# Grouping the work beside the offset convolution: two pixel groups and four taps at every second step, three weight rows in three banks

## The chip, the cores and the metric

The kernel runs on 8 cores of one Trainium2 chip. Every core does two images of a batch of 16, without talking to the others. The metric is the device time in microseconds (us) of the slowest core. Three runs of the kernel before took 548.54, 551.54 and 551.53 us, median 551.53.

## The reference, cut to what matters

Two residual blocks, each on a group-normalised input of shape 128 channels x 56 x 56 per image:

```
x = x + L0(_gn(x), ...)    # 3x3 grouped conv, 1x1 convs, nine per-pixel tap weights, attention over two branches
x = x + L1(_gn(x), ...)    # deformable 3x3 conv, then group norm and relu

# in L0
k = relu(bn(conv(x, ke_w, 8 groups, 3x3)))
w = conv(relu(bn(conv(stack(x, k), em1_w))), em2_w) + em2_bias;  w = gn(w)
v = bn(conv(x, c1_w))
y = relu(bn(sum over 9 taps of shifted(v) * w[tap]))
out = y * a[0] + k * a[1]             # a from a small softmax of mean(y + k)

# in L1
offset = conv(x, offset_w, 3x3) + offset_b        # 18 channels: dy, dx of nine taps
out = sum over taps of deform_w[tap] @ bilinear(x at pixel + tap + offset)
out = relu(group_norm(out))
```

## The kernel before, in words

A core works through one list of stages, `ORDER_OF_WORK`, made by `work_order()`. Each engine walks the same list and issues what its part of a stage is, so the list sets the order on every engine at once. SP (the DMA queue) has an order of its own, written out: for image 0 it stores the ten pixel groups (`store_pixels`, L843), moves the offsets of round 0 (`move_offsets`, L834), loads the sources of band 0 (`load_sources`, L858), moves the offsets of round 1, and goes on with the sources of the next bands. `bank_uses()` goes through the list too and gives each use one of the eight PSUM banks; on TensorE, a use waits (`bank_free`) until the reader of that bank's previous use is done.

The stretch in question comes when image 0 enters L1 while image 1 is still in L0:

- **Offset steps** `("off", 0, i, t)`: `CHUNKS` = 7 chunks of 8 rows are done in two rounds (four chunks, then three), nine taps each: 18 steps, u = 0 to 17. A step is four (or three) fp32 matmuls of 128x32 by 128x448 (L1754) that go to four column quarters of the array, into bank 4 (round 0) or 5 (round 1). After u = 8 and u = 17 stands `off_split`, which cuts the offsets into three bf16 parts: ScalarE L1082, VectorE L1467, ScalarE L1086, VectorE L786.
- **Pixels** `("pixels", 0, k)`, k = 0 to 9: four transposes each (L1798) of 128 columns, bank 6 for all; ScalarE reads the bank (L1091), SP stores it. These are the sources that the deformable convolution gathers from.
- **Tap weights of image 1**, three parts of three taps: `rows` (TensorE L1674, into banks 7, 6, 7), `weights` (VectorE L1333, then ScalarE's copy L1043) and `w_low` (VectorE L1343). The diagonals that `rows` reads come from VectorE and ScalarE (L1037).
- **Taps of image 1**, chunks 0 to 2 (`EARLY` = 3): 27 taps, each two fp32r matmuls of 448 columns (L1725, L1726) into bank u % 4 and one product on VectorE (L1367); twice in a chunk VectorE adds a pair (L1373), and GpSimd adds six products in a chunk to `y_im` (L941). `y_relu` (ScalarE L1058) waits for the chunk's last sum. Tap 0 needs weight part 0, tap 1 part 1, and tap 2 part 2. The list `early` holds the 27 taps and two y_relu, 29 items, item 18 being y_relu of chunk 0.

Before, step 3, 4 and 5 each carry one part of the weights, steps 6 to 17 two or three items of `early` each, and steps 3 to 12 one pixel group each. Behind step 17 the deformable convolution of image 0 begins: `hats` (TensorE L1815, banks 0 to 3), ScalarE's distances (L1123), hat and cut (L1127, L1133), VectorE's product (L1497), and one band later the samples (L1771) and the convolution (L1782); taps of image 1 lie beside it as well. The first hats need banks 0 and 1 (last used by taps 24 and 25) and the moved offsets of chunk 1.

Of the kernel before, what the change touches and what calls it, by code (L numbers as in the profile page):

```python
# [75 lines left out]
PIX_GROUPS = HW // PIX_ROWS * TSTEP  # L76
# [78 lines left out]
def hats_at(g, t):  # L155

    if g == BANDS or t == TAPS:
        return []
    q = g * TAPS + t
    first = [q] if q % (TILES * TAPS) == 0 else []  # L160
    return first + ([q + 1] if (q + 1) % (TILES * TAPS) else [])
# [32 lines left out]

EARLY = 3
BESIDE_OFF = 3
TAPS_AT = BESIDE_OFF + 3
ROW_BANKS = ((7, 3, 6), (7, 6, 7))
BY_PE = (1, 3, 5)
FINISH = CHUNKS  # L200

# [19 lines left out]
def work_order():  # L221
# [6 lines left out]
    out = [("x_stats", 0), ("x_mean", 0), ("x_scale", 0), ("x_norm", 0), ("x_stats", 1), ("x_mean", 1), ("x_scale", 1),  # L228
           ("keep_clock", 10)]
# [60 lines left out]
    steps = len(OFF_ROUNDS) * TAPS  # L290
    for u in range(steps):
        i, t = divmod(u, TAPS)
        out += [("off", 0, i, t)]
        if u == 0:
            out += [("em2", 1, last), ("w_stats", 1, last), ("w_moments", 1)]
        elif u == 1:
            out += [("w_mean", 1), ("w_var", 1)]
        elif u == 2:
            out += [("w_scale", 1), *[("diag", 1, p) for p in range(3)]]
        elif u < TAPS_AT:  # L300
            out += [("rows", 1, u - BESIDE_OFF), ("weights", 1, u - BESIDE_OFF), ("w_low", 1, u - BESIDE_OFF)]
        else:
            beside_off = steps - TAPS_AT
            v = u - TAPS_AT
            out += early[v * len(early) // beside_off:(v + 1) * len(early) // beside_off]
        if BESIDE_OFF <= u < BESIDE_OFF + PIX_GROUPS:
            out += [("pixels", 0, u - BESIDE_OFF)]
        if t == TAPS - 1:
            out += [("off_split", 0, i)]

# [49 lines left out]

NORM_PIECES = 2
ORDER_OF_WORK = work_order()
ORDER_PLACE = {stage: i for i, stage in enumerate(ORDER_OF_WORK)}
SMALLS = ("x_mean", "w_mean", "rows", "hidden", "logits", "x1_mean", "d_mean", "far")
# [5 lines left out]
def bank_uses():  # L370

    places, latest, taken, held = {}, {}, {}, set()
    beside_deform = [0]

    def take(use, *banks):
        before = []
        for b in banks:
            if latest.get(b) is not None and latest[b] not in before:
                before.append(latest[b])
            latest[b] = use  # L380
            taken[b] = len(places)
        places[use] = banks, before

    def side(s):
        i, beside_deform[0] = beside_deform[0], beside_deform[0] + 1
        return 6 + i % 2

    def ring(use):


        done = CHUNKS - EARLY
        banks = (4, 5)
        if use[0] == "sample":
            banks += (6,) if done <= step < done + 3 or step > done + 4 else ()
            banks += (7,) if done <= step < done + 3 or step > done + 6 else ()
        b = min((b for b in banks if b not in held), key=lambda b: taken.get(b, -1))
        take(use, b)
        return b
    step = None
    for stage, *at in ORDER_OF_WORK:  # L400
        if stage in SMALLS:
            take((stage, *at), ROW_BANKS[at[0]][at[1]] if stage == "rows" else 7)
        elif stage == "x1_mm":
            take((stage, *at), BY_PE.index(at[1]))
        elif stage == "ke" and at[2] == 0:
            take(("ke", *at[:2]), at[1] % 2 if at[0] == 0 else 0)
        elif stage == "c1":
            take(("c1", *at), 2 if at[0] == 0 else 4)
        elif stage == "em1":
            take(("em1", *at), 4 + at[1] % 2 if at[0] == 0 else 4)  # L410
        elif stage == "em2":
            take(("em2", *at), *{(0, CHUNKS - 1): (1, 5), }.get(tuple(at), (6, 3)))
        elif stage == "tap":
            n, c, p = at
            u = c * TAPS + p
            if n == 0:
                take(("tap", n, u), (1, 2, 5)[u % 3])
            else:
                take(("tap", n, u), u % 4 if step is None else side(step))
        elif stage == "pixels":  # L420
            take((stage, *at), 6)
        elif stage == "off" and at[2] == 0:
            take(("off", *at[:2]), 4 + at[1] if at[0] == 0 else 7)
        elif stage == "step":
            step, t = at
            for q in hats_at(step, t):
                take(("hats", q), 2 * (q % 2), 2 * (q % 2) + 1)
            for use in RING[step][t]:
                if use[0] == "sample":
                    ring(use)  # L430
            for i, p, taps in CONV_WORK[step][t]:
                if taps[0] == 0:
                    held.add(ring(("conv", i, p)))
                if taps[-1] == TAPS - 1:
                    b = places["conv", i, p][0][0]
                    held.discard(b)
                    taken[b] = len(places)
    return places


BANKS = bank_uses()


# [1553 lines left out]
```

## Time and profile before

| | us |
|---|---|
| runs | 548.54, 551.54, 551.53 (median 551.53) |
| profiled execution | 549.62 |
| its span on the slowest core (core 3) | 547.8 |
| spans of the eight cores | 545.1 to 547.8 |
| TensorE matmul busy | 478.9 (87%) |
| VectorE busy | 327.1 (60%) |
| ScalarE busy | 355.2 (65%) |
| GpSimd busy | 115.0 (21%) |

All busy times are of core 3 within its span. PE is TensorE, DVE is VectorE, ACT is ScalarE, POOL is GpSimd and SP is the DMA queue's engine. The shares are means over stages with quite different limits, so what a change is worth must be read from its own stretch, here 166 to 242 us of the span. The mean granted clock of TensorE over the span is 0.964 to 0.972 on the eight cores, where 1.00 is 2.4 GHz.

### The profile page before, as it was taken

How to read it: one execution, taken by the hardware profiler on the slowest of the kernel's cores; microseconds unless marked ns; L12 is line 12 of the kernel's file. 1: busy time of each engine (PE TensorE's matmuls, PEld its weight loads, DVE VectorE, ACT ScalarE, POOL GpSimd, SP SyncE). 2: the span in 40 equal slices, each digit the busy share in tenths (PEclk: the TensorE clock that was granted, in tenths of full speed). 3: DMA queues.
4: the chain of work that ended last, by engine and by line, in shares of the span. 5: the costliest groups of instructions: out<-in, count | busy, mean ns of one | idle time of the engine just before them, and what ended most of it. 6: DMA issues, size and time to landing. Idle time of an engine off the chain costs nothing.

```text
span 547.8 us, 7188 instructions; the slowest of 8 cores (545.1 to 547.8 us)
## 1 busy us (share of the span) xinstructions
PE 478.9 (87%) x2324; PEld 288.5 (53%) x2324; DVE 327.1 (60%) x750; ACT 355.2 (65%) x833; POOL 115.0 (21%) x137
## 2 busy tenths in 40 slices
PE   0399989999786998789999989999998999999990
PEld 0344435555332454556666666654675666676660
DVE  3502277999775488777665886552556555456304
ACT  1246544332321434899998997675899999999733
POOL 1000004677402067442220322010100121000000
PEclk9999999999887998799999999999999999999996
DMA  8767625213000121111101110421111111121403
GB/s 186 203 151 168 149 50 118 65 43 93 20 0 3 52 76 40 51 34 39 46 27 45 45 44 25 135 64 35 50 53 48 45 46 46 53 56 42 151 0 122
DMA packets 17203, 37.25 MB, mean 68 GB/s; under 512 B 5889, under 2 KB 7957, under 8 KB 17032
## 3 DMA queue, kind: packets, MB, share of 16 engines
q1 hardware_dynamic: 17160, 36.74, 24.8%
q8 instruction: 20, 0.33, 0.2%
q14 instruction: 23, 0.19, 0.1%
HBM read 17.66 MB, written 6.65 MB: 44 GB/s over the span
## 4 chain that ended last, share of the span: by engine, by line
PE 48%; ACT 19%; issue 16%; DVE 10%; SPq 3%; DMA 2%; POOL 1%; ACTq 0%; POOLq 0%; DVEq 0%
PE pair L1771 8%; PE pair L1782 7%; ACT pair L1123 6%; PE pair L1754 6%; PE pair L1688 5%; PE pair L1815 5%; PE pair L1725 4%; ACT S L1127 3%; ACT sampled L1101 3%; PE pair L1726 3%; PE pair L1703 2%; PE pair L1696 2%; PE pair L1704 2%; PE pair L1798 1%; DVE xp L1367 1%
## 5 line engine op out<-in xcount | busy, mean ns | idle before, releaser
L1497 DVE SCALAR_TENSOR_TENSOR S<-pair,S 121x280 f32<-121x280 f32 (+1 forms) x180 | 86.8, 482 | 89.6 <-ACT S L1127 78.3
L1123 ACT ACTIVATE pair<-pair 121x560 f32<-121x560 f32 (+1 forms) x180 | 126.4, 702 | 21.5 <-PE pair L1815 20.8
L1771 PE MATMUL pair<-S,gT 121*128 121x225 f32 (+3 forms) x416 | 133.2, 404 | 3.3 <-DMA gT<-pixels 0.9
L1782 PE MATMUL pair<-sampled,def_w 128*128 128x280 f32 (+2 forms) x378 | 123.6, 415 | 0.7 <-ACT sampled L1101 0.7
L1101 ACT ACTIVATE sampled<-pair 128x225 f32<-128x225 f32 (+2 forms) x208 | 86.1, 416 | 14.9 <-PE pair L1771 14.1
L1367 DVE SCALAR_TENSOR_TENSOR xp<-pair,gw,vp 128x448 f32<-128x448 f32 x119 | 77.6, 678 | 18.5 <-PE pair L1726 17.2
L1127 ACT ACTIVATE S<-pair 121x280 f32<-121x280 f32 (+1 forms) x180 | 81.0, 450 | 0.1
L1771 PEld LDWEIGHTS pair<-S,gT 121*128 121x128 f32 x416 | 68.6, 192 | 20.0 <-ACT sampled L1101 6.6
L1782 PEld LDWEIGHTS pair<-sampled,def_w 128*128 128x128 f32 x378 | 68.8, 189 | 16.2 <-ACT sampled L1101 4.6
L941 POOL TENSOR_TENSOR y_im<-y_im,xp 128x448 f32<-128x448 f32 x40 | 42.9, 1073 | 62.6 <-DVE xp L1373 57.8
L1815 PE MATMUL pair<-R,sel 101*121 101x280 bf16 (+1 forms) x180 | 43.0, 322 | 10.4 <-DVE S L1497 9.5
L1507 DVE TENSOR_SCALAR S<-S 121x280 f32<-121x280 f32 (+1 forms) x144 | 51.2, 363 | 0.0
L925 POOL TENSOR_TENSOR rstd<-var,half_neg 128x1 f32<-128x1 f32 x8 | 4.4, 549 | 219.6 <-DVE var L1261 219.6
L941 POOL TENSOR_TENSOR xp<-xp 128x448 f32<-128x448 f32 x40 | 40.5, 1013 | 29.0 <-DVE xp L1373 25.6
L1815 PEld LDWEIGHTS pair<-R,sel 101*121 101x121 bf16 x180 | 20.3, 139 | 43.4 <-DVE S L1497 31.0
L1815 PE MATMUL pair<-y_im,sel 101*121 101x280 bf16 (+1 forms) x180 | 40.0, 304 | 3.3 <-DVE S L1497 2.4
L1754 PE MATMUL pair<-xp,off_w 128*32 128x448 f32 x252 | 36.7, 592 | 2.6 <-ACT xp L1015 2.6
L1688 PE MATMUL pair<-stage,ke_w_sb 96*32 96x448 f32 x336 | 37.3, 552 | 0.6 <-DMA stage<-xp 0.6
L1815 PEld LDWEIGHTS pair<-y_im,sel 101*121 101x121 bf16 x180 | 19.6, 133 | 30.8 <-DVE S L1497 23.2
L1725 PE MATMUL pair<-h_im,inv_hi 128*128 128x448 f32 x63 | 32.4, 514 | 0.0
L1725 PE MATMUL pair<-h,inv_hi 128*128 128x448 f32 x63 | 29.2, 463 | 1.3 <-DVE xp L1367 1.2
L1286 DVE TENSOR_TENSOR h<-y_im,h 64x448 fp32r<-64x448 f32 x7 | 4.4, 623 | 35.9 <-ACT y_im L1053 35.9
(165 smaller groups left out, 566.1 us busy)
## 6 DMA issues: line engine op xcount, KB each, us to landing
gT<-pixels SPq DMA_DIRECT2D x220, 55.0 KB
stage<-xp SPq DMA_DIRECT2D x48, 130.2 KB, 2.4
stage<-xp SPq DMA_DIRECT2D x72, 72.2 KB, 2.1
x<-in_x SPq DMA_DIRECT2D x2, 896.0 KB, 7.6
pixels<-sampled SPq DMA_DIRECT2D x10, 168.0 KB
out<-d_im SPq DMA_DIRECT2D x1, 1568.0 KB, 5.6
x<-in_x SPq DMA_DIRECT2D x2, 672.0 KB, 9.3
out<-vp SPq DMA_DIRECT2D x3, 448.0 KB, 3.6
```

Of the source, the lines that this page charges most:

```text
L941: pool.tensor_tensor(y, y, prod(n, (c * ADDS + j) % PROD_SLOTS), ALU.add).then_inc(added.sem, 1)
L1101: nc.scalar.activation(samples_of(i)[:, t0:t0 + nt, at:at + n], src, ACT.Copy, scale=1.0 if i < ACT_CUTS else -1.0).then_inc(slot_read.sem, 1)
L1123: nc.scalar.activation(both, both, ACT.Abs).then_inc(ax_ready.sem, 1)
L1127: nc.scalar.activation(s_tap(q), bank[2 * (q % 2)][0:SRC, 0:columns(q // TAPS)], ACT.Relu, scale=-1.0, bias=1.0).then_inc(hx_ready.sem, 1)
L1367: nc.vector.scalar_tensor_tensor(to, rows3(place[:, 0:CPX]), gw[:, 1, t:t + 1], shifted(vp_of[n], t, c), ALU.add, ALU.mult).then_inc(prod_ ...
L1497: nc.vector.scalar_tensor_tensor(to, bank[2 * (q % 2) + 1][0:SRC, 0:columns(q // TAPS)], -1.0, to, ALU.add, ALU.mult).then_inc(p_ready.sem, 1)
L1688: last = mm(place[i * QUARTER:(i + 1) * QUARTER, 0:CPX], ke_w[:, i, row, :], seen, start=row == 0, stop=row == COLS - 1)
L1725: mm(place, inv_hi[:, TAP_ORDER[p], :], chunk(h_of[n], c), start=True, stop=False)
L1754: last = mm(place[j * REP:(j + 1) * REP, 0:CPX], off_w[:, t, :], shifted(x, t, c), start=t == 0, stop=t == TAPS - 1)
L1771: mm(bank[BANKS["sample", i, k][0][0]][:, 0:nt * SIZE[b] * SIZE[j]], gT_of[i % 2][:, j, :], s_of(i)[:, t0:t0 + nt, :, START[j]:START[j] + ...
L1782: last = mm(bank[BANKS["conv", i, p][0][0]][:, 0:n], def_w[:, t, :], samples_of(i)[:, t, at:at + n], start=t == 0, stop=t == TAPS - 1)
L1815: got = mm(bank[2 * (q % 2) + 1 - a][0:SRC, 0:n], sel[:, a * TAPS + tap_q, :], R_of[d][:, at:at + n], start=True, stop=True)
```

## The change

The last two of the constants change, and the loop that fills the 18 steps:

```
-TAPS_AT = BESIDE_OFF + 3
-ROW_BANKS = ((7, 3, 6), (7, 6, 7))
+TAPS_AT = BESIDE_OFF + 2
+ROW_BANKS = ((7, 3, 6), (7, 6, 5))
...
-        elif u < TAPS_AT:
-            out += [("rows", 1, u - BESIDE_OFF), ("weights", 1, u - BESIDE_OFF), ("w_low", 1, u - BESIDE_OFF)]
-        else:
-            beside_off = steps - TAPS_AT
-            v = u - TAPS_AT
+        elif u == BESIDE_OFF:
+            out += [("rows", 1, 0), ("rows", 1, 1), ("weights", 1, 0), ("weights", 1, 1), ("w_low", 1, 0)]
+            out += [("rows", 1, 2), ("weights", 1, 2), ("w_low", 1, 1), ("w_low", 1, 2)]
+        elif u % 2:
+            beside_off = (steps - TAPS_AT + 1) // 2
+            v = (u - TAPS_AT) // 2
             out += early[v * len(early) // beside_off:(v + 1) * len(early) // beside_off]
-        if BESIDE_OFF <= u < BESIDE_OFF + PIX_GROUPS:
-            out += [("pixels", 0, u - BESIDE_OFF)]
+        if u % 2 and TAPS_AT <= u < TAPS_AT + PIX_GROUPS:
+            out += [("pixels", 0, u - TAPS_AT), ("pixels", 0, u - TAPS_AT + 1)]
...
         elif stage == "pixels":
-            take((stage, *at), 6)
+            take((stage, *at), 6 + at[1] % 2 if at[0] == 0 else 6)
```

After it, step 3 carries all three parts of the weights (rows 0, 1 and 2 in banks 7, 6, 5), step 4 nothing, and steps 5, 7, 9, 11, 13, 15 and 17 carry the items of `early`: 4, 4, 4, 4, 4, 4 and 5 of the 29. Steps 5, 7, 9, 11 and 13 carry two pixel groups each behind them, in banks 6 and 7. Even steps from 4 on carry nothing, except `off_split` after step 8.

## Rows read from the trace of the kernel before

**Rows 1.** Chain of waits, 212 to 215 us: start, duration, engine, tile, line.
```profile
212.45 0.57 issue
213.02 0.68 DVE xp L1367
...
214.32 0.58 ACT d_im L1086
```
**Rows 2.** Busy time by stretch, core 3 (PE, PEld, DVE, ACT, POOL; clock, DMA).
```profile
187.00:213.00 26.00, 25.79 (x151) 14.23 (x149) 20.95 (x34) 7.37 (x14) 15.15 (x14) 1.00 0.21 61
213.00:235.00 22.00, 16.89 (x62) 11.41 (x62) 16.95 (x33) 17.75 (x44) 10.80 (x10) 0.77 0.20 56
```
**Rows 3.** Timeline of TensorE, steps 13 to 15: start, duration, line.
```profile
202.26 0.60 PE L1798 MATMUL pair<-ident,xp 128*84 128x128 f32 x4
202.78 0.96 PE L1754 MATMUL pair<-xp,off_w 128*32 128x448 f32 x6
...
204.69 0.96 PE L1754 MATMUL pair<-xp,off_w 128*32 128x448 f32 x6
205.58 0.47 PE L1725 MATMUL pair<-h_im,inv_hi 128*128 128x448 f32 x1
...
206.10 0.36 PE L1725 MATMUL pair<-h_im,inv_hi 128*128 128x448 f32 x1
206.30 0.37 PE L1726 MATMUL pair<-h_im,inv_lo 128*128 128x448 f32 x1
206.60 0.95 PE L1754 MATMUL pair<-xp,off_w 128*32 128x448 f32 x6
```
**Rows 4.** Chain of waits, ke matmuls of three groups and of one.
```profile
55.89 2.39 PE pair L1688 x24
...
87.55 0.89 PE pair L1688 x8
```
**Rows 5.** Timeline of TensorE, rows and pixels; idle before and its releaser in brackets.
```profile
178.40 1.00 PE L1674 MATMUL pair<-y_im,ones_sb 128*128 128x384 f32 x2
179.24 0.60 PE L1798 MATMUL pair<-ident,xp 128*84 128x128 f32 x4
...
181.09 0.91 PE L1674 MATMUL pair<-y_im,ones_sb 128*128 128x384 f32 x2 [0.35 <-ACT sampled L1091]
182.65 0.70 PE L1798 MATMUL pair<-ident,xp 128*84 128x128 f32 x4 [0.65 <-DVE y_im L1333]
```
**Rows 6.** Timelines of ScalarE and VectorE, diagonals, first weight and last low part.
```profile
177.68 1.86 ACT L1037 ACTIVATE y_im<-ident,gw 128x128 f32<-128x128 f32 x6 [9.01 <-DVE gw L1317]
...
179.44 0.56 DVE L1333 TENSOR_TENSOR y_im<-pair,em_w_sb 128x384 f32<-128x384 f32 x1 [1.20 <-PE pair L1674]
...
186.28 0.56 DVE L1343 TENSOR_TENSOR inv_lo<-y_im,inv_hi 128x384 fp32r<-128x384 f32 x1 [0.59 <-ACT inv_hi L1043]
```
**Rows 7.** Timeline of VectorE, 211 to 214 us.
```profile
211.11 0.62 DVE L1373 TENSOR_TENSOR xp<-xp 128x448 f32<-128x448 f32 x1
211.64 2.06 DVE L1367 SCALAR_TENSOR_TENSOR xp<-pair,gw,vp 128x448 f32<-128x448 f32 x3
213.61 0.67 DVE L1467 SCALAR_TENSOR_TENSOR d_im<-pair,vecs,d_im 96x448 f32<-96x448 f32 x1
```
**Rows 8.** Timeline of SP, moves and sources; last, the page's row of the staging.
```profile
203.86 9.01 SPq L834 DMA_DIRECT2D R<-d_im  x12
212.91 8.40 SPq L858 DMA_DIRECT2D gT<-pixels  x11
...
stage<-xp SPq DMA_DIRECT2D x72, 72.2 KB, 2.1
```
**Rows 9.** The page's costliest groups, GpSimd's sums: busy, mean ns, idle before.
```profile
L941 POOL TENSOR_TENSOR y_im<-y_im,xp 128x448 f32<-128x448 f32 x40 | 42.9, 1073 | 62.6 <-DVE xp L1373 57.8
```
**Rows 10.** Timeline of TensorE, the first sample.
```profile
228.49 1.57 PE L1771 MATMUL pair<-S,gT 121*128 121x360 f32 x2 [0.16 <-ACT S L1133]
```
**Rows 11.** Busy time by stretch, core 0.
```profile
213.00:235.00 22.00, 18.60 (x69) 12.62 (x68) 18.33 (x35) 20.26 (x52) 10.44 (x10) 0.69 0.21 58
```

## The prediction

> **What bounds the kernel now.** I read the chain of waits first, around the stretch that the diff names. Up to 212.45 us it runs through TensorE: an offset step (L1754), then taps (L1725, L1726), then the next step; TensorE's own work ends at 212.45, and only then does the chain pass to VectorE's product (L1367) and ScalarE's second part of the offsets (L1086) [rows 1]. The table by stretches says the same: from 187 to 213 us TensorE is busy 25.79 of 26 us, VectorE 20.95, ScalarE 7.37, GpSimd 15.15, at a granted clock of 1.00, the 2.4 GHz level [rows 2]. So each us taken from TensorE here is a us, until VectorE's queue ends later than TensorE's. Last comes TensorE's timeline, for what its time is made of.
>
> **The price of a step that stands alone.** In step 14 (two taps, no pixels) the step starts at 204.69, the first tap at 205.58, the next step at 206.60: 1.91 us for one step and four tap matmuls [rows 3]. What would it be without a change of neighbour? Two tap matmuls start 0.21 apart (206.10 to 206.30, same group). For steps without a neighbour no full-clock row shows two offset steps together. The nearest are the ke matmuls, also four column quarters of 32 with 448 columns: eight instructions alone take 0.89, 24 together 2.39, so each further group of eight costs 0.75 [rows 4]. 0.75 + 4 x 0.205 = 1.57, against 1.91: 0.34 is lost around each lone step (0.14 in it, 0.10 before it, 0.10 in the first tap behind it). Bounds for the saving of a merged pair: 0.15, what the ke rows alone give (2 x 0.89 less 0.89 + 0.75), and 0.34. I take 0.33, since the before and after of a lone step are read directly in this stretch. A pixel group is 0.52 from its first transpose to the step behind it (202.26 to 202.78) [rows 3], of which 0.10 is that same transition and some 0.44 the transposes.
>
> **Part 1, the groups of two.** Steps 3 to 17 have fourteen separations now; afterwards 3|4, 5|6, 7|8, 9|10, 11|12, 13|14 and 15|16 remain, seven. 7 x 0.33 = 2.3 us less on TensorE. All matmuls stay the same in number and shape.
>
> **Part 2, the three weights together.** Now each part of the rows waits for a bank or a reader: 0.35 us before 181.09 and 0.65 before 182.65 [rows 5]. With banks 7, 6 and 5 the three rows matmuls follow each other from 178.40: 0.84, then 0.64 each (at full clock; the bounds are 0.64 and the 0.84 of the first), ending about 180.5; the diagonals of ScalarE end at 179.54 and keep up [rows 6]. Steps 4 and 5 follow to 182.2. VectorE and ScalarE in the meantime run weights 0 at 179.44, weights 1 at 180.1, low 0 at 180.65 (ScalarE's copy of 0 is assumed as long as a weight, 0.56), weights 2 at 181.25, low 1 at 181.8, low 2 at 182.4 to 183.0, each 0.56, instead of 186.84 for the last now [rows 6]. The third tap needs low 2, so TensorE waits there until 183.05, some 0.2. Tap 0 to 3 are through at 183.9.
>
> **Sum on TensorE.** A full round is then 2 pixel groups 0.96, 2 steps 1.65, 4 taps 1.75: 4.36 us. The bursts (4, 4, 4, 4, 3, 4, 4 taps) end at 183.9, 188.25, 192.6, 196.95, 200.9, 205.3 and 208.75. Now TensorE is through at 212.45 by the chain [rows 1], some 0.2 later by the modelled end of its last matmul; I count 212.6. That makes it 3.9 us earlier: 2.3 from merging, 1.0 from the two waits, the rest from transitions of the rows and pixel parts.
>
> **What VectorE gives back.** A tap costs it 0.60 and a pair sum 0.53 (2.06 for three products, 211.11 to 211.64 for a sum) [rows 7]. In the middle a round asks for 2.4 to 3.5 us of the 4.36, and four banks hold a burst of four, so TensorE does not wait. The last burst comes at 207.2; its four products and one pair sum make VectorE end at 207.85 + 4 x 0.60 + 0.53 = 210.8, against 213.61 now, when the split's remainder (L1467) starts [rows 7]. ScalarE's second part (L1086), and behind it on ScalarE the first distances, move with it: that part ends at 214.90 now [rows 1], at 212.1 then. So 3.9 us become 2.8. The split of round 0 now stands on VectorE in front of taps 8 to 11 instead of behind its burst: it waits for ScalarE twice and ends at 192.8, taps 8 to 11 at 195.3, before TensorE needs bank 0 at 195.3. Cost: nothing, by a hair; the bound is 0.3.
>
> The Trainium skill (TensorEngine Tiling (Array Packing), PSUM Bottleneck) says that reading PSUM may become the bottleneck once TensorE is made faster by tiling. By that rule alone the gain would be VectorE's; here VectorE's own work from 183.0 is 27 x 0.60 + 6 x 0.53 + 1.5 = 20.9 us, which would end at 203.9, so it binds only the tail, 1.1 us of the 3.9.
>
> **Queues passed.** SP stores the pixels, then moves round 0's offsets, then loads the sources [rows 8]. Pixels 8 and 9 now follow the u = 13 burst, and ScalarE must run y_relu(1, 0) ahead of them. GpSimd's six sums of chunk 0 (1.07 each) [rows 9] start at 186.0 and end about 194.6, and ScalarE reaches that y_relu at 198.5: no wait. The last store is issued at 202.8 instead of 203.5. The moves of chunk 1 are issued to 207.6 (six at 0.75), and with 2.1 us to land, the page's value for the staging transfers [rows 8], they are in at 209.7. The first hats (L1815) need them and tap 25's bank, free at 210.2: both just in time. The gain can hardly exceed 3.3 us for that reason. Behind it, sources 0 are issued until 220.7, in at 223; the first sample at 228.49 [rows 10] becomes 225.7. Moves of round 1 end at about 227.4; the hats that need them are those of the third band, more than a band of samples later. Nothing on SP takes the gain; from 234 us ScalarE and TensorE are bound by what they do themselves, so it should reach the end.
>
> **Sum.** The profiled execution took 549.62 us with a span of 547.8; less 2.8, 546.8. The runs' median, 551.53, lies 1.9 above it, the lowest 1.1 below; against the median the sum is 548.7. I predict 548.0, between the two.
>
> **Rivals.**
> 1. *The merge saves little* (0.15 a pair or less). TensorE then ends at 208.75 + 1.3 to 2.3, VectorE keeps up, and the gain is 0.5 to 1.5: 550.5 against the median. For it: the pair of offset steps at full clock is in no row. Against it: 0.10 before and behind each lone step are read directly.
> 2. *The clock falls further behind the bursts* (slower). Between 213 and 235 us TensorE waits for single products and the granted clock is 0.77 on core 3, 0.69 on core 0 [rows 2, 11]. Core 3's 16.89 us of busy time are 13.0 at the full level and 26.0 at the half one; less its 5.1 idle us that is at most 4.0 longer. With the 2.8 taken off: 1.2 slower, 552.7. It decides from some 0.60 granted in that stretch. For it: a longer wait between bursts and hats. Against: that wait was 0.42 us, and becomes about 1.4. The reverse, fewer half-clock us, gives up to 2 more.
> 3. *TensorE is held below the full level all along.* The row shows 1.00 from 187 to 213 at 25.79 busy us of 26 [rows 2]; the change packs it no denser than that, only sooner. A level g makes the 28.3 us from 180.4 to 208.75 into 28.3 / g: the gain of 2.8 is gone at 0.91, and the time is 1% above now at 0.77; the half level, the only lower one in my rows, would add 28.3. The Trainium skill (TensorE: Matmul & The Clock Gate, What's actually happening) speaks of a limit of 13/16 once three cores of a die run dense matmuls; by it, that stretch would be 6.5 us longer, an estimate that ends at 555.2. No row shows that level in this stretch.
> 4. *ScalarE's y_relu(1, 0) holds the last pixels.* It decides when GpSimd is through with chunk 0 only after 204: then stores, moves and hats are later than now, by as much. The estimate is 194.6, ten us of room. That the order is another than said I exclude: pixels at 5, 7, 9, 11, 13, taps at those, 15 and 17, read off the loop.
>
> **Chances.** Forecast (gain 2 to 3.5) 0.62; rival 1, 0.16; rival 2, 0.08; its reverse 0.08; rivals 3 and 4, 0.03 each. This measurement tells some 1% (5.5 us) from no change; the forecast is half of that. Faster by over 1% needs the reverse of rival 2 and a low draw: 0.08. Slower by over 1%: rivals 3 and 4, 0.05. Within: 0.87. The range takes in rival 1 and half of the spread of the runs shown (3.0): 544.5 to 551.5.
>
> **What would show it.** In the profile after: offset steps in pairs of 1.6 to 1.7 us; no idle of TensorE from 178.4 to 182; w_low 2 done at 183; the last tap at 208.8 and VectorE's L1467 at 210.8; L1086 ending at 212.1 and the first sample at 225.7, on core 3's scale (x1's normalisation at 166.95). Wrong would be: pairs of 1.8 and more, idle time of TensorE between bursts "by DVE", hats waiting for a DMA, or a granted clock under 0.6 behind 209.

## The result, and the profile after

The changed kernel took 549.0 us median (545.26 to 551.59, 13 runs) beside 550.85 (548.54 to 551.54, 13 runs): the ratio is 0.9962, 95% interval 0.9943 to 0.998, so 2.1 us less, between 1.1 and 3.1. The three executions shown ahead of the prediction had a median of 551.53, the thirteen together 550.85. The profiled execution took 547.66 us with a span of 545.8, where before it was 549.62 with 547.8.

The slowest core is another one now (core 6), and cores reach the stretch at different times. So milestones are counted on each core from the start of image 0's x1 normalisation (ScalarE L1015, after: L1016; 166.95 on core 3 before). A line of the changed file stands one lower than before: L1467 is L1468, L1754 is L1755.

Start of the milestone after the normalisation (for the last w_low, its end), us, median of eight cores, in brackets the earliest core:

| kernel | last w_low ends | round 1's remainder (L1467) | first hats | first sample | image 1's normalisation |
|---|---|---|---|---|---|
| before | 20.00 (19.89) | 46.78 (46.66) | 46.37 (46.25) | 61.69 | 164.09 |
| after | 16.22 (15.98) | 44.06 (43.82) | 43.65 (43.41) | 59.20 | 161.09 |

On the median core 2.7 us are gained where the stretch ends, 2.5 at the first sample, 3.0 a hundred us later: nothing downstream took the gain. The 2.1 of the time and the 2.7 of the milestone do not differ by more than the interval of the time allows. TensorE's timeline, core 5, the core with the earliest milestones, whose normalisation starts at 168.47:

```profile
176.75 3.22 PE L1755 MATMUL pair<-xp,off_w 128*32 128x448 f32 x16
179.90 2.29 PE L1675 MATMUL pair<-y_im,ones_sb 128*128 128x384 f32 x6
182.11 1.73 PE L1755 MATMUL pair<-xp,off_w 128*32 128x448 f32 x16
...
185.53 1.04 PE L1799 MATMUL pair<-ident,xp 128*84 128x128 f32 x8
186.49 1.72 PE L1755 MATMUL pair<-xp,off_w 128*32 128x448 f32 x16
...
189.89 1.03 PE L1799 MATMUL pair<-ident,xp 128*84 128x128 f32 x8
190.86 1.71 PE L1755 MATMUL pair<-xp,off_w 128*32 128x448 f32 x14
```

The three rows matmuls stand together with no wait, where [rows 5] had idle times of 0.35 and 0.65. Two offset steps take 1.72 where one took 0.96 [rows 3], and from pair to pair it is 4.37 us (190.86 less 186.49). The end of the stretch on the same core, first TensorE, then VectorE, the idle time before a row and its releaser in brackets:

```profile
210.21 0.37 PE L1727 MATMUL pair<-h_im,inv_lo 128*128 128x448 f32 x1
211.88 1.00 PE L1816 MATMUL pair<-R,sel 101*121 101x280 bf16 x4 [1.31 <-DVE xp L1368]
...
209.98 0.62 DVE L1374 TENSOR_TENSOR xp<-xp 128x448 f32<-128x448 f32 x1
210.51 1.86 DVE L1368 SCALAR_TENSOR_TENSOR xp<-pair,gw,vp 128x448 f32<-128x448 f32 x3
212.29 0.67 DVE L1468 SCALAR_TENSOR_TENSOR d_im<-pair,vecs,d_im 96x448 f32<-96x448 f32 x1
```

TensorE is through with its taps 41.9 us after the normalisation (210.21 and 0.2; before: 45.65, the prediction's 212.6 less 166.95) and then waits 1.31 us for a product, where before it waited 0.42 (core 3):

```profile
213.20 0.99 PE L1815 MATMUL pair<-R,sel 101*121 101x280 bf16 x4 [0.42 <-DVE xp L1367]
```

VectorE's remainder comes at 43.82: that is the tail which gives back a part of TensorE's lead. On core 6, the slowest, the same stretch reads otherwise (chain of waits, then busy time by stretch with the granted clock third from the end):

```profile
174.63 3.15 PE pair L1755 x16
177.77 3.54 PE pair L1675 x6
181.32 1.66 PE pair L1755 x16
```
```profile
166.00:174.00 8.00, 5.62 (x22) 1.70 (x22) 4.71 (x13) 1.39 (x1) 2.71 (x1) 0.56 0.02 6
174.00:182.00 8.00, 8.00 (x33) 3.19 (x37) 3.83 (x15) 2.92 (x8) 0.55 (x1) 0.59 0.00 0
```

Here TensorE stays near its 1.2 GHz level until the rows are through (3.54 us for them, not 2.29), the last w_low ends at 17.84 and L1468 comes at 45.76, 1.9 later than on core 5. Two of the eight cores had this after (2 and 6), one before (core 6: 47.90 against 46.66). What it cost the whole execution is bounded by core 5: its span is 544.9 against core 6's 545.8, although it began the normalisation 2.8 us later (168.47 against 165.66). Without the half level through the rows, core 6 would have left core 5 as the slowest, 0.9 us earlier.

### The profile page after: what moved, and what is told of

It is laid out like the page before. It is cut to its first block, busy times and chain, and to the rows that moved or that the text cites. A ratio compares the mean times of both kernels' runs of the same rounds, so it can differ in the third digit from the quotient of the medians.

```text
span 545.8 us, 7188 instructions; the slowest of 8 cores (539.8 to 545.8 us)
## 1 busy us (share of the span) xinstructions
PE 476.8 (87%) x2324; PEld 289.1 (53%) x2324; DVE 326.4 (60%) x750; ACT 355.8 (65%) x833; POOL 115.2 (21%) x137
## 4 chain that ended last, share of the span: by engine, by line
PE 43%; ACT 19%; issue 17%; DVE 11%; SPq 5%; DMA 2%; POOL 1%; ACTq 0%; POOLq 0%; DVEq 0%
PE pair L1772 8%; PE pair L1783 6%; ACT pair L1124 6%; PE pair L1755 6%; SPq L822 5%; PE pair L1816 5%; PE pair L1726 4%; PE pair L1689 3%; ACT sampled L1102 3%; ACT S L1128 3%; PE pair L1727 3%; DVE xp L1368 2%; PE pair L1799 2%; ACT S L1134 1%; DMA x<-in_x 1%
## 5 line engine op out<-in xcount | busy, mean ns | idle before, releaser
L1102 ACT ACTIVATE sampled<-pair 128x225 f32<-128x225 f32 (+2 forms) x208 | 85.8, 414 | 14.5 <-PE pair L1772 13.7
L1816 PEld LDWEIGHTS pair<-R,sel 101*121 101x121 bf16 x180 | 20.3, 139 | 44.4 <-DVE S L1498 31.2
L1755 PE MATMUL pair<-xp,off_w 128*32 128x448 f32 x252 | 36.0, 602 | 2.6 <-ACT xp L1016 2.6
```

Source lines behind the costliest of these rows:

```text
L1102: nc.scalar.activation(samples_of(i)[:, t0:t0 + nt, at:at + n], src, ACT.Copy, scale=1.0 if i < ACT_CUTS else -1.0).then_inc(slot_read.sem, 1)
L1755: last = mm(place[j * REP:(j + 1) * REP, 0:CPX], off_w[:, t, :], shifted(x, t, c), start=t == 0, stop=t == TAPS - 1)
L1816: got = mm(bank[2 * (q % 2) + 1 - a][0:SRC, 0:n], sel[:, a * TAPS + tap_q, :], R_of[d][:, at:at + n], start=True, stop=True)
```

## The experiments

Every time ratio is against the kernel before, run beside it. The milestones are those of the table above, from one profiled execution each, and "not timed" means that there was no other. Steps 0 to 3 and the work beside them are the same in all kernels down to the short last burst, yet the median start of the first weight part (L1333 or L1334) lies between 12.54 and 13.13 in them, depending on how many cores are at the half level. So the earliest cores are compared, and a few tenths between two medians mean nothing.

| kernel | last w_low ends | remainder | first sample | time ratio (95%) |
|---|---|---|---|---|
| weights alone | 16.45 (16.01) | 46.73 (46.29) | 61.52 | 0.9986 (0.9973 to 0.9999) |
| weights, two pixel banks | 16.95 (15.98) | 46.56 (45.56) | 61.52 | not timed |
| groups alone | 17.79 (17.72) | 45.59 (45.52) | 60.20 | 0.9978 (0.9963 to 0.9994) |
| change with one pixel bank | 16.06 (16.05) | 48.67 (48.63) | 63.30 | 1.0038 (1.0025 to 1.0051) |
| groups of three steps | 16.05 (16.04) | 45.16 (45.12) | 59.70 | 0.9970 (0.9958 to 0.9981) |
| short last burst | 16.25 (16.04) | 43.36 (43.14) | 58.55 | 0.9934 (0.9913 to 0.9955) |
| clock kept | 14.75 (14.73) | 42.61 (42.58) | 57.44 | 0.9914 (0.9897 to 0.9931) |
| first half of it | 15.07 (14.97) | 42.91 (42.81) | 58.11 | not timed |
| second half of it | 16.70 (16.00) | 44.56 (43.85) | 59.03 | not timed |
| short burst and clock kept | 14.75 (14.74) | 41.85 (41.84) | 56.29 | 0.9901 (0.9881 to 0.9921) |

### Weights alone

```
-ROW_BANKS = ((7, 3, 6), (7, 6, 7))
+ROW_BANKS = ((7, 3, 6), (7, 6, 5))
...
-        elif u < TAPS_AT:                    # TAPS_AT stays BESIDE_OFF + 3
-            out += [("rows", 1, u - BESIDE_OFF), ...]
-        else:
+        elif u == BESIDE_OFF:
+            out += [("rows", 1, 0), ("rows", 1, 1), ("weights", 1, 0), ...]   # as in the change
+        elif u >= TAPS_AT:
```

> The kernel before with the three weight parts together at step 3 in banks 7, 6, 5; taps and pixels stay at every step as before. Milestones are counted from the start of image 0's x1 normalisation on each core, median of eight cores; before: first tap product 20.30, round 1's remainder on VectorE (L1467) 46.78, first sample 61.69. Theory (two separate savings: waits of the weights, and the loss around each lone offset step): TensorE reaches the first tap 1.6 us earlier, and since the bursts stay short at the end, VectorE's tail gives nothing back: L1467 at 45.2, time 1.6 us less (0.3%). Rival (all of the gain is from merging steps): no change, 46.8.

The last w_low ended 3.9 us earlier, as in the change, but L1467's answer came only 0.37 earlier on the earliest core. TensorE's timeline of core 4 (normalisation at 167.18) shows why:

```profile
178.78 2.19 PE L1675 MATMUL pair<-y_im,ones_sb 128*128 128x384 f32 x6 [1.41 <-DVE y_im L1323]
180.96 0.70 PE L1799 MATMUL pair<-ident,xp 128*84 128x128 f32 x4
181.59 0.97 PE L1755 MATMUL pair<-xp,off_w 128*32 128x448 f32 x8
183.17 0.70 PE L1799 MATMUL pair<-ident,xp 128*84 128x128 f32 x4 [0.60 <-ACT sampled L1092]
```

The second pixel group waits 0.60 for bank 6, whose reader on ScalarE stands behind the third weight copy. The wait was not taken away but passed on, and the steps 3 to 6 still stand alone. Neither the theory's 1.6 nor the rival's nothing; the time fell by 0.8 us (0.1 to 1.5).

### Weights alone, pixels in two banks

```
-            take((stage, *at), 6)
+            take((stage, *at), 6 + at[1] % 2 if at[0] == 0 else 6)
```

> The weights together at step 3, taps and pixels at every step as before (first experiment), but the pixel groups alternate between banks 6 and 7. The first experiment gained only 0.4 us: there the second pixel group waited 0.60 us for bank 6, whose reader on ScalarE stands behind the third weight copy. Theory: that wait moves away and L1468 comes 0.5 to 0.6 earlier than there (45.7 instead of 46.29 on the best cores). Rival (TensorE is bound by something else at steps 4 to 6): 46.2 to 46.3.

45.56 on the earliest core, 0.73 before the last kernel, where the theory said 0.5 to 0.6. On that core (7, normalisation at 166.59) TensorE waits for nothing between the rows and the first hats, and there for 0.42, as in the kernel before:

```profile
211.74 0.99 PE L1816 MATMUL pair<-R,sel 101*121 101x280 bf16 x4 [0.42 <-DVE xp L1368]
```

So the weights together with the second pixel bank are worth 1.10 (46.66 less 45.56). Four cores had the half level through the rows here and are at 47.5, so the medians mean little.

### Groups alone

```
-ROW_BANKS = ((7, 3, 6), (7, 6, 5))
+ROW_BANKS = ((7, 3, 6), (7, 6, 7))
...
-        elif u == BESIDE_OFF:  ...  elif u % 2:
+        if BESIDE_OFF <= u < BESIDE_OFF + 3:
+            out += [("rows", 1, u - BESIDE_OFF), ("weights", 1, u - BESIDE_OFF), ("w_low", 1, u - BESIDE_OFF)]
+        if u % 2 and u >= TAPS_AT:
```

> The changed kernel with the three weight parts at steps 3, 4 and 5 again (banks 7, 6, 7), but taps and two pixel groups at every second step as in the change. Theory: the merged steps cost 1.65 for two instead of 2 x 0.89 plus transitions; the third tap waits for the last low part some 1.3 us longer than in the changed kernel, so L1467 comes at 45.3 (changed: 44.06), time 1.3 to 1.5 us less than before. Rival (the weights make all of the gain): 46.5 or later. If both parts add up, e1's and e2's gains sum to about 3.1, of which the changed kernel had 2.7.

45.52 on the earliest core and 45.59 on the median, near the 45.3; on the earliest cores 1.1 us before the kernel before, and 1.7 behind the change. The third tap waits as said (core 5):

```profile
183.80 0.44 PE L1725 MATMUL pair<-h_im,inv_hi 128*128 128x448 f32 x1 [1.07 <-DVE inv_lo L1343]
```

The first experiment and this one sum to 0.4 + 1.1 = 1.5 on the earliest cores, and the change has 2.84. That sum is not a fair one, as this kernel has the two pixel banks and the first had one. With two banks the weights are worth 1.10 and the sum is 2.2, in which the second bank counts twice; that bank without either part was not run. The start of TensorE's last tap, which leaves VectorE's tail out, tells the parts apart (earliest core, us after the normalisation):

| before | weights, two pixel banks | groups alone | after |
|---|---|---|---|
| 45.47 | 44.37 | 43.44 | 41.74 |

The weights with the bank give 1.10 and the groups then 2.63; in the other order it is 2.03 for the groups with the bank and then 1.70. Each part is worth 0.6 more beside the other, since early taps wait for late weights, as the row above shows.

### The change with one pixel bank

```
-            take((stage, *at), 6 + at[1] % 2 if at[0] == 0 else 6)
+            take((stage, *at), 6)
```

> The changed kernel with all ten pixel groups of image 0 in bank 6 again, two of them one behind the other. Theory (the alternation of banks 6 and 7 is needed for the pairs): the second group of each pair waits until ScalarE has read the first, about 0.6 to 0.7 us, five times, so L1468 comes 3.0 us later than in the changed kernel (milestones from the x1 normalisation: 46.9 instead of 43.8 on the cores with the best start), as late as before the change (46.66), and the whole gain is gone. Rival (TensorE's lead is given back by VectorE's tail anyway): under 1 us later.

TensorE, core 1:

```profile
184.42 0.60 PE L1799 MATMUL pair<-ident,xp 128*84 128x128 f32 x4
185.70 0.70 PE L1799 MATMUL pair<-ident,xp 128*84 128x128 f32 x4 [0.68 <-ACT sampled L1092]
186.33 1.72 PE L1755 MATMUL pair<-xp,off_w 128*32 128x448 f32 x16
...
189.74 0.60 PE L1799 MATMUL pair<-ident,xp 128*84 128x128 f32 x4
191.02 0.70 PE L1799 MATMUL pair<-ident,xp 128*84 128x128 f32 x4 [0.68 <-ACT sampled L1092]
191.65 1.72 PE L1755 MATMUL pair<-xp,off_w 128*32 128x448 f32 x14
```

The wait is 0.68, as expected, but a round costs 5.32 (191.65 less 186.33) where it costs 4.37 in the change: 0.95 more, not the 0.6 to 0.7 that the theory took for the whole loss. Two groups in a row take 0.96 from the first transpose to the step (185.53 to 186.49 on core 5 after), and here 1.91 (184.42 to 186.33): besides the wait, 0.27 goes to the break between them. Five times 0.95 is 4.75, nearly the 4.81 of the milestone (48.63 less 43.82, where the theory had 46.9), and the time is above the kernel before. Without the second bank the rest of the change loses 2.0 us at the milestone.

### Groups of three steps

```
-        elif u % 2:
-            beside_off = (steps - TAPS_AT + 1) // 2
-            v = (u - TAPS_AT) // 2
+        elif u % 3 == 2:
+            beside_off = (steps - TAPS_AT) // 3 + 1
+            v = (u - TAPS_AT) // 3
...             # pixel groups 0-2, 3-5, 6-7, 8-9 after steps 5, 8, 11, 14
```

> The changed kernel with groups at every third step: bursts of 5, 6, 6, 5 and 5 taps after steps 5, 8, 11, 14, 17 and 3, 3, 2, 2 pixel groups. Theory (0.33 us per separation taken away, but a longer tail on VectorE and the last pixels only after step 14): TensorE is through 0.3 to 0.7 us earlier than in the changed kernel, L1468 at 43.2 to 43.7 on the best cores, but the offsets of chunk 1 land about 1 us later, so the first hats wait for them (a DMA, not a product) and come at 43.8 to 44.4 against 43.41; the time is within 0.5 us of the changed kernel. Rival (larger groups go on paying 0.33 each to the end): 0.7 us less. Rival (four banks are too few for bursts of six): TensorE idle in each burst, 1 us or more.

45.12 instead of 43.2 to 43.7: the theory was wrong on TensorE's part, the second rival right in kind. TensorE's last tap starts 1.1 us later than in the change (42.86 against 41.74), not 0.3 to 0.7 earlier. Core 6 (normalisation at 166.63), first the burst of six and the third pixel group, then the first hats:

```profile
191.10 0.47 PE L1727 MATMUL pair<-h_im,inv_hi 128*128 128x448 f32 x1 [0.27 <-DVE xp L1369]
191.41 0.37 PE L1728 MATMUL pair<-h_im,inv_lo 128*128 128x448 f32 x1
191.62 1.04 PE L1800 MATMUL pair<-ident,xp 128*84 128x128 f32 x8
192.91 0.70 PE L1800 MATMUL pair<-ident,xp 128*84 128x128 f32 x4 [0.25 <-ACT sampled L1093]
193.53 2.48 PE L1756 MATMUL pair<-xp,off_w 128*32 128x448 f32 x18
...
212.16 1.16 PE L1817 MATMUL pair<-R,sel 101*121 101x280 bf16 x4 [2.27 <-DMA R<-d_im]
```

The sixth tap of a burst waits for a bank, and so does the third pixel group: with four and two banks, the groups of two steps run through and those of three do not. Three steps themselves go on saving: 2.42 us from the first of them to the tap behind them (186.11 to 188.53). The expected DMA wait is there: the hats wait 2.27 us for chunk 1's offsets, whose moves could only start at 206.29, and come at 45.5 instead of the 43.8 to 44.4 of the theory. The time did stay within 0.5 us of the change (0.9970 against 0.9962), so the 1.3 us that the milestone lost on the earliest core do not show in it.

### A short last burst

```
+CUTS = (0, 4, 8, 12, 16, 21, 26, 29)
...
-            out += early[v * len(early) // beside_off:(v + 1) * len(early) // beside_off]
+            out += early[CUTS[v]:CUTS[v + 1]]
```

> The changed kernel with bursts of 4, 4, 4, 4, 4, 5 and 2 taps instead of 4, 4, 4, 4, 3, 4 and 4. Theory (VectorE's tail of four products and a sum gives back 1.1 us of TensorE's gain): L1467 at 43.2 instead of 44.06 and the hats at 42.8, where they begin to be bounded by the landing of chunk 1's offsets; TensorE ends at the same time; 0.9 us less than the changed kernel. Rival (the tail is not what sets the hats): no milestone moves. Rival (a burst of five waits for bank 0 and pushes the last steps): TensorE shows idle in that burst and L1467 stays.

43.14 on the earliest cores and 42.75 for the hats, as the theory had them (it said 43.2 and 42.8), though the gain over the change is 0.7, not 0.9. TensorE's burst of five on core 0 shows no idle time, and the hats then wait 0.54 us (`209.46`) instead of 1.31:

```profile
209.46 1.00 PE L1817 MATMUL pair<-R,sel 101*121 101x280 bf16 x4 [0.54 <-DVE xp L1369]
```

### The clock kept

```
-           ..., ("x1_mean", 0), ("keep_clock", 5), ("x1_scale", 0)]
+           ..., ("x1_mean", 0), ("keep_clock", 14), ("x1_scale", 0)]
...
-            out += [("w_mean", 1), ("w_var", 1)]
+            out += [("keep_clock", 6), ("w_mean", 1), ("w_var", 1)]
```

> The changed kernel with more keep_clock matmuls (128x128, results unused) in TensorE's waits: 14 instead of 5 before x1's scale of image 0, and 6 more before image 1's w_mean. Theory (the half level during steps 0 to 3 and the rows costs 1.6 us on all cores and another 1.2 to 1.8 on those where it lasts through the rows, as cores 2 and 6 of the changed kernel): the clock stays at 1.00 between 166 and 182, the first weight part comes at 11.0 instead of 12.70, L1467 at 42.3, and the spread over cores (43.8 to 45.8) shrinks to 0.3; time 2 to 3.5 us less than the changed kernel. Rival (the chain through VectorE's and GpSimd's small steps covers the slow matmuls): first weight part at 12.3 or later, and under 0.7 us gained on the median. Rival (the added matmuls push step 0): step 0 starts later than the end of the normalisation.

Core 5, TensorE:

```profile
168.25 0.96 PE L1755 MATMUL pair<-xp,off_w 128*32 128x448 f32 x8 [0.44 <-ACT xp L1016]
...
171.27 1.60 PE L1657 MATMUL pair<-pair_avg 128*128 128x128 f32 x12
...
173.55 1.72 PE L1755 MATMUL pair<-xp,off_w 128*32 128x448 f32 x16
176.67 2.19 PE L1675 MATMUL pair<-y_im,ones_sb 128*128 128x384 f32 x6 [1.40 <-DVE y_im L1323]
```
```profile
166.00:174.00 8.00, 7.32 (x61) 4.65 (x63) 5.57 (x16) 1.73 (x1) 2.80 (x2) 1.00 0.01 4
174.00:182.00 8.00, 6.60 (x45) 3.00 (x38) 5.68 (x18) 3.44 (x9) 0.55 (x1) 1.00 0.00 0
```

Steps 2 and 3 take 1.72 together, where they took 3.22, and the rows then wait 1.40 for VectorE's diagonals: this part is no longer TensorE's. Step 0 takes 0.96 and stands behind 0.44 us of idle time. In the change it takes 1.72 and stands behind 2.45 (core 5):

```profile
170.34 1.72 PE L1755 MATMUL pair<-xp,off_w 128*32 128x448 f32 x8 [2.45 <-ACT xp L1016]
```
L1468 comes at 42.61, 1.45 before the change on the median and 1.24 on the earliest core, and seven cores lie within 0.04 of each other (42.58 to 42.62; core 3, where the added matmuls themselves ran low and pushed step 0 by 1.1, is at 43.49). The first weight part came at 11.24, not 11.0, L1468 at 42.61, not 42.3, and the spread is 0.9 with core 3 and not 0.3; on that core the second rival was right. The expected 2 to 3.5 us of time are there. The ratio is 0.9914 where the change had 0.9962, some 2.6 us less (the two were timed on different occasions, each beside the kernel before; by the two intervals between 1.2 and 4.0). That is consistent with the 1.45 of the median core and does not show that the slowest core had lost more.

### Its two halves

> The changed kernel with only the first of the two additions of the clock experiment: 14 instead of 5 keep_clock matmuls before x1's scale of image 0. With both, the first weight part came at 11.24 instead of 12.54 on the cores with the best start, and no core had the half level between 174 and 182. Theory (TensorE's idle time before step 0 is what lets the clock fall, so this half does most): first weight part at 11.3 to 11.6, steps 0 and 1 at 0.96 each. Rival (the idle time of 1.6 us before w_mean lets it fall again): steps 2 and 3 and the rows at the half level on some cores, up to 13.7.

> The changed kernel with only the second addition: 6 keep_clock matmuls before image 1's w_mean. Theory (idle time before step 0 decides): step 0 and the em2 behind it stay at 1.72 and the half level, the first weight part stays at 12.5 on the best cores; what this half can do is to end the half level sooner, so that no core has it in the rows (none at 13.7). Rival (both halves share the gain): 11.9 on the best cores.

With the first half, the first weight part comes at 11.45 on the earliest core and 11.55 on the median, so this half does most, as the theory said. TensorE, first core 0, then core 1:

```profile
162.71 3.37 PE L1657 MATMUL pair<-pair_avg 128*128 128x128 f32 x28
166.52 0.96 PE L1755 MATMUL pair<-xp,off_w 128*32 128x448 f32 x8 [0.44 <-ACT xp L1016]
...
171.83 3.08 PE L1755 MATMUL pair<-xp,off_w 128*32 128x448 f32 x16
```
```profile
164.30 5.00 PE L1657 MATMUL pair<-pair_avg 128*128 128x128 f32 x28
169.23 0.96 PE L1755 MATMUL pair<-xp,off_w 128*32 128x448 f32 x8
```

The rival is right as well, but costs little: behind the idle time before w_mean the clock falls again on all eight cores, where steps 2 and 3 take 2.60 to 3.08 together instead of 1.72. It is back within the rows (2.41 to 2.66 for them), and against both halves this costs 0.2 to 0.45 us at the first weight part, where a 13.7 would have been 2.5. The one late core (core 1, 12.59) is late for another reason: its added matmuls took 5.00 us instead of 3.37 and pushed step 0 by 1.1, as on core 3 of the kernel with both halves.

The second half alone does not help the median (13.19 against 12.70, one execution each). Core 3, normalisation at 166.57:

```profile
171.89 1.72 PE L1755 MATMUL pair<-xp,off_w 128*32 128x448 f32 x8
173.54 1.81 PE L1657 MATMUL pair<-pair_avg 128*128 128x128 f32 x12
...
175.71 1.72 PE L1755 MATMUL pair<-xp,off_w 128*32 128x448 f32 x16
178.84 2.19 PE L1675 MATMUL pair<-y_im,ones_sb 128*128 128x384 f32 x6 [1.41 <-DVE y_im L1323]
```

The work ahead of them still runs at the half level, so the added matmuls start late and stand in front of w_mean: its input was ready on VectorE at 174.3, and it started at 175.19. But no core had the half level between 174 and 182 us, which the theory said.

### Both together

> The fourth and fifth experiments together: bursts of 4, 4, 4, 4, 4, 5, 2 and the added keep_clock matmuls. Theory (both gains lie one behind the other on the same path): L1469 at 42.61 less 0.7 = 41.9 on nearly all cores; the hats are bounded by the landing of chunk 1's offsets at about 41.5 or later, so a part of the 0.7 can go; time 1.0 to 1.3% less than before (the parts had 0.66% and 0.86%, the change itself 0.38%). Rival (SP's queue of stores and moves binds now): hats no earlier than 42.2, and no gain over the clock alone.

41.84 to 41.87 on six cores, 0.76 before the clock alone, and 0.9901: 5.4 us less than before, the lowest ratio of this study, at the edge of the 1.0 to 1.3% that were expected; its interval overlaps that of the clock alone. On the other two cores (1 and 2) the added matmuls pushed step 0 by 1.1, and they are at 42.7. The rival, that SP's queue binds, is out: the hats came at 41.44 behind a product, so the landing of chunk 1's offsets did not bind them either.

## Why the prediction was right or wrong

The time (548.0 predicted, 549.0 measured; 2.8 us of gain said, 2.1 measured) lies in the range, and the forecast's mechanism, fewer separations and no waits of the weights less VectorE's tail, is the one seen. The 548.0 was set between the profiled execution and a median of three that later fell from 551.53 to 550.85, so the gain is the better measure of it. Step by step, on core 3's scale of the prediction less its 166.95:

- *A merged pair saves 0.33.* Said: 1.65 for two steps and 4.36 for a round; measured 4.37. The transitions read beside the lone steps were what merging took away; the lower bound from the ke rows alone was too careful. With the weights and the bank in place, the groups moved the last tap by 2.63 us, where seven separations and "the rest from transitions" were to give 2.9. The Trainium skill (TensorEngine Tiling (Array Packing), Key Properties) says that a change of tiling mode drains TensorE; the two times 0.10 and the 0.14 around a lone step are what that would come to here. No run separates such a drain from another cost of the change of neighbour, so the size of the loss is shown and its cause inside TensorE is not.
- *The weights.* Said: last w_low at 16.05 (183.0), measured 15.98 on the earliest core. The 1.0 us for the two waits was 1.10 with two pixel banks and 0.37 with one. So the term holds only with the second pixel bank, which the prediction does not name: it counts two pixel groups at 0.96 as if they could not wait. Without that bank each round is 0.95 longer and the milestone 4.8 later. The term came out because the change also brought that bank, not because its working had asked for it.
- *VectorE's tail.* Said: TensorE through at 41.8 (208.75), L1467's answer at 43.85; measured 41.9 and 43.82. From the last tap to the remainder it is 1.19 us before and with single steps, and 2.08 after: 0.89 given back, where 1.1 was said. The short last burst got 0.7 of it back. The 0.60 for a product is not what the row quoted for it says (2.06 for three, with a wait in it), but the trace after has it: three in 1.78 (210.51 to 212.29).
- *Queues.* Hats said at 43.3, measured 43.41 on the earliest core, by a product. The bound from SP's moves was real but too tight. In groups of three the moves of chunk 1 are issued to about 210.8 (206.29 and six of 0.75) and the hats that wait for them start at 212.16: some 1.4 us to land, not the 2.1 taken from the larger staging transfers. With the short burst the hats came at 42.75 and still waited for a product.
- *y_relu behind GpSimd*: on ScalarE it starts at 200.22 on core 5 with no wait, and the pixels of step 13 behind it wait for TensorE; rival 4 is out. So is the one of a lower clock under dense work: 190 to 212 us was at 0.94 to 1.00 on all cores. The limit of 13/16 in rival 3 stands in the Trainium skill (TensorE: Matmul & The Clock Gate, Seeing it yourself); that is 0.81, and no core had so low a mean in this stretch, so here the measurement decides against it.
- *What was missed.* The prediction reasoned on one core and on the clock behind the bursts (rival 2). The clock mattered ahead of them too: all cores run step 0 at the half level, and some stay there through the rows. On cores 2 and 6 L1468 comes at 45.57 and 45.76, 1.75 and 1.94 behind the earliest core; the one such core before was 1.24 behind. The kept clock shows that this level costs 1.24 us even on the earliest core. It is not shown that it made the measured gain (2.1) smaller than the median core's (2.7): the interval of the time holds both, and in the profiled execution it can account for 0.9 us at most. How many cores are hit differs by execution, from none (groups of three) to four (weights, two pixel banks), and is not shown to be an effect of the change.

Rival 1 (a merge saves little) fell with the 4.37. Rival 2's stretch (212 to 234 us) had 0.69 to 0.84 on all cores, before and after; it took nothing that a milestone shows beyond 0.2 us between hats and samples.

## What to carry to other kernels

Here a group of small matmuls that uses quarters of the array lost about a third of a us when it stood alone among full ones. So group such work, but only as far as the banks let the other engines follow: without the second pixel bank the milestone came 4.8 us later, and a third step in the group cost 1.3. A saving can hang on a resource that the sum does not name, so ask of every term which bank and which reader it takes for granted. When two parts are measured alone, make sure that both have the same banks before their sum is compared with the whole. With a time set by the slowest of eight cores, read all cores, and look for a stretch where the clock is low: filling two waits with cheap matmuls moved the milestone by another 1.2 us on the earliest core and 1.45 on the median, about half of what the reordering gave (2.8 and 2.7); the times, 2.6 and 2.1 us, have intervals too wide to rank the two.

## What the runs showed of the hardware

- Filling TensorE's idle time ahead of step 0 (2.45 us, then 0.44) raised the granted clock over 166 to 174 us from 0.53 to 0.79 (eight cores, after) to 1.00 on seven of eight cores, and step 0 from 1.72 to 0.96 us. Filler that meets the half level is itself slow: the 14 matmuls took 3.37 us on seven cores and 5.00 on core 3, and step 0 behind them was late by 1.1. The same happened on one core with the first half and on two with the short burst, four of 24 in all.
- A pause between two groups costs more than its idle time: 0.68 us of it made a round 0.95 longer, in five rounds.
- In one execution of one program the cores differ in how long the half level lasts: 43.82 to 45.76 us at the same milestone (after).
